# Layernorm sums moved into the loops before them, and transposes evacuated by ScalarE alone

### What does this kernel compute?

```python
def _ffn(x, weight, bias):            # both operands quantized in blocks of 32
    xq, xs = _mx_quantize(x)          # scale = max|block| / 7.5, nearest value of a 6-bit grid
    wq, ws = _mx_quantize(weight)
    return (xq * xs) @ (wq * ws).T + bias

def _retention(X):                    # 8 heads of 128, causal decay, per-head normalization
    scores = q @ k.T / sqrt(DH) * decay
    ret = scores @ v
    return (ret - mean) * rsqrt(var + 1e-6)

x = x + 0.5 * _ffn(_layernorm(x))
x = x + (silu(_layernorm(x) @ W_G) * _retention(_layernorm(x))) @ W_O
x = x + 0.5 * _ffn(_layernorm(x))
```

### What does the change do?

The sums of the layernorm after FFN 1 are issued inside the loop of FFN 1, each chunk once its residual addition has ended (two chunks after the loop). Those of the layernorm ahead of FFN 2 are issued inside the W_O loop. The separate passes are gone; `ln_tail` stays where it was. In the stage that transposes the normalized rows, the copies out of PSUM alternated between ScalarE and VectorE; now ScalarE does all of them, as in the other uses of `transpose_1024`.

```diff
-        def ln_chunk(src3d, rc, gate_ld=None):
+        def ln_chunk(src3d, rc, gate_ld=None, gate_v=None):
             if gate_ld is not None:
                 c.wait("scalar", "ld", gate_ld)
+            if gate_v is not None:
+                c.wait("scalar", "v", gate_v)
...
-        def transpose_1024(src_bf, dst_fn, alt=False):
+        def transpose_1024(src_bf, dst_fn):
             t0 = c.cnt["t"]
             s0 = c.cnt["s"]
-            v0 = c.cnt["v"]
             for kc in range(KC):
                 pt = pt0 if kc % 2 == 0 else pt1
-                if not alt:
-                    c.wait("tensor", "s", s0 + kc - 1)
-                elif kc % 2 == 0:
-                    c.wait("tensor", "s", s0 + kc // 2)
-                else:
-                    c.wait("tensor", "v", v0 + (kc - 1) // 2)
+                c.wait("tensor", "s", s0 + kc - 1)
                 c.op("tensor", "transpose", pt[:],
                      src_bf[:, kc * 128:(kc + 1) * 128], id_sb).inc("t")
-                if alt and kc % 2 == 1:
-                    c.wait("vector", "t", t0 + kc + 1)
-                    c.op("vector", "tensor_copy", dst_fn(kc), pt[:]).inc("v")
-                else:
-                    c.wait("scalar", "t", t0 + kc + 1)
-                    c.op("scalar", "copy", dst_fn(kc), pt[:]).inc("s")
+                c.wait("scalar", "t", t0 + kc + 1)
+                c.op("scalar", "copy", dst_fn(kc), pt[:]).inc("s")
...
             if not build_wdt:
-                for rc in range(RC):
-                    ln_chunk(x_sb, rc)
+                if not ln_hoisted:
+                    for rc in range(RC):
+                        ln_chunk(x_sb, rc)
                 ln_tail(EPS_LN)
...
                 if rc >= 2:
                     ffn_evac(rc - 2)
+                    if ln_next:
+                        ln_chunk(x_sb, rc - 2, gate_v=ev_done[rc - 2])
...
             ffn_evac(RC - 1)
+            if ln_next:
+                ln_chunk(x_sb, RC - 2, gate_v=ev_done[RC - 2])
+                ln_chunk(x_sb, RC - 1, gate_v=ev_done[RC - 1])
...
-        for rc in range(RC):
-            ln_chunk(x_sb, rc)
         ln_tail(EPS_LN)
...
                            lambda kc, rr=rc: tt_sb[:, kc, rr * 128:(rr + 1) * 128],
-                           alt=True)
...
             wo_ev.append(c.cnt["v"])
+            ln_chunk(x_sb, rc, gate_v=wo_ev[-1])
```

More of the change, by code:

```diff
@@ L321, in q_B2, with ffn_sublayer @@
             return c.cnt["v"]
-        def transpose_1024(src_bf, dst_fn, alt=False):
+        def transpose_1024(src_bf, dst_fn):
             t0 = c.cnt["t"]
             s0 = c.cnt["s"]
-            v0 = c.cnt["v"]
             for kc in range(KC):
                 pt = pt0 if kc % 2 == 0 else pt1
-                if not alt:
-                    c.wait("tensor", "s", s0 + kc - 1)
-                elif kc % 2 == 0:
-                    c.wait("tensor", "s", s0 + kc // 2)
-                else:
-                    c.wait("tensor", "v", v0 + (kc - 1) // 2)
+                c.wait("tensor", "s", s0 + kc - 1)
                 c.op("tensor", "transpose", pt[:],
                      src_bf[:, kc * 128:(kc + 1) * 128], id_sb).inc("t")
-                if alt and kc % 2 == 1:
-                    c.wait("vector", "t", t0 + kc + 1)
-                    c.op("vector", "tensor_copy", dst_fn(kc), pt[:]).inc("v")
-                else:
-                    c.wait("scalar", "t", t0 + kc + 1)
-                    c.op("scalar", "copy", dst_fn(kc), pt[:]).inc("s")
+                c.wait("scalar", "t", t0 + kc + 1)
+                c.op("scalar", "copy", dst_fn(kc), pt[:]).inc("s")
             return c.cnt["s"]
-        def ffn_sublayer(build_wdt, emit_out=False):
+        def ffn_sublayer(build_wdt, emit_out=False, ln_hoisted=False,
+                         ln_next=False):
             if not build_wdt:
-                for rc in range(RC):
-                    ln_chunk(x_sb, rc)
+                if not ln_hoisted:
+                    for rc in range(RC):
+                        ln_chunk(x_sb, rc)
                 ln_tail(EPS_LN)
@@ L501, in ffn_sublayer @@
             ffn_evac(RC - 1)
-        ffn_sublayer(build_wdt=True)
+            if ln_next:
+                ln_chunk(x_sb, RC - 2, gate_v=ev_done[RC - 2])
+                ln_chunk(x_sb, RC - 1, gate_v=ev_done[RC - 1])
+        ffn_sublayer(build_wdt=True, ln_next=True)
         c.fence()
@@ L543, in emit @@
             transpose_1024(t2row_sb[rc % 2],
-                           lambda kc, rr=rc: tt_sb[:, kc, rr * 128:(rr + 1) * 128],
-                           alt=True)
+                           lambda kc, rr=rc: tt_sb[:, kc, rr * 128:(rr + 1) * 128])
             t2tr.append(c.cnt["t"])
@@ L854, in emit @@
             return
-        ffn_sublayer(build_wdt=False, emit_out=True)
+        ffn_sublayer(build_wdt=False, emit_out=True,
+                     ln_hoisted=True)
         c.wait("gpsimd", "g")
```

### What does the profiler show before the change?

How to read it: one execution, slowest core, us unless ns; L and a number is a source line. 1 busy time by engine, 2 the same in 40 slices (tenths; PEclk the granted TensorE clock), 3 DMA queues, 4 the chain that set the end, 5 groups by cost and what they waited for, 6 DMA issues and landing times.

```text
span 1821.8 us, 15211 instructions; the slowest of 8 cores (1815.1 to 1821.8 us)
## 1 busy us (share of the span) xinstructions
PE 811.0 (45%) x3834; PEld 354.0 (19%) x3904; DVE 1004.1 (55%) x1353; ACT 524.6 (29%) x1350; POOL 29.7 (2%) x53
## 2 busy tenths in 40 slices
PE   0001144454432356849594555544428304444445
PEld 0000011111111122324242222322213101111111
DVE  2998888888822333330105445544432158888884
ACT  0445222222254200003234444444420542222220
POOL 0000000000000100000000000000001000000000
PEclk9999966666565578879897777677668756666666
DMA  7100100000001354540200000000033300000000
GB/s 232 35 23 1 46 0 0 0 1 0 0 0 69 136 178 139 171 139 24 70 1 1 1 1 1 1 1 1 1 101 120 103 0 24 23 24 35 23 24 35
DMA packets 19043, 81.27 MB, mean 45 GB/s; under 512 B 2192, under 2 KB 2192, under 8 KB 16656
## 3 DMA queue, kind: packets, MB, share of 16 engines
q1 hardware_dynamic: 11904, 53.02, 9.1%
q0 software_dynamic: 7056, 27.27, 4.2%
HBM read 61.41 MB, written 18.87 MB: 44 GB/s over the span
## 4 chain that ended last, share of the span: by engine, by line
PE 40%; DVE 28%; issue 12%; ACT 12%; DMA 6%; SPq 1%; DVEq 1%; ACTq 0%; POOL 0%; POOLq 0%
PE psc L60 32%; DVE arena L60 28%; ACT arena L60 11%; PE pbig L60 4%; PE pt L60 3%; DMA arena<-wo 1%; DMA arena<-wq 1%; DMA arena<-wf 1%; DMA arena<-wv 1%; DMA arena<-wk 1%; SPq L60 1%; DMA arena<-wg 1%; DVEq L68 1%; ACTq L68 0%; DMA xspill<-arena 0%
## 5 line engine op out<-in xcount | busy, mean ns | idle before, releaser
L60 PE MATMUL psc<-arena 128*128 128x512 bf16 (+1 forms) x2170 | 631.0, 443 | 148.7 <-DVE arena L60 129.0
L60 PE MATMUL pt<-arena 128*128 128x128 bf16 x576 | 131.0, 263 | 852.2 <-ACT arena L60 590.4
L60 PEld LDWEIGHTS psc<-arena 128*128 128x128 bf16 (+1 forms) x2240 | 226.5, 107 | 494.9 <-issue 336.9
L60 DVE TENSOR_SCALAR arena<-arena 128x1024 f32<-128x1024 f32 (+4 forms) x348 | 169.2, 506 | 173.3 <-ACT arena L60 152.2
L60 DVE TENSOR_TENSOR arena<-arena 128x1024 f32<-128x1024 f32 (+2 forms) x220 | 249.5, 1134 | 24.5 <-DVE arena L60 2.1
L60 DVE SCALAR_TENSOR_TENSOR arena<-arena 128x1024 f32<-128x1024 f32 (+3 forms) x211 | 240.4, 1139 | 29.4 <-ACT arena L60 7.9
L60 PEld LDWEIGHTS pt<-arena 128*128 128x128 bf16 x576 | 59.7, 104 | 933.7 <-issue 920.8
L60 ACT ACTIVATE arena<-arena 128x1024 f32<-128x1024 f32 (+2 forms) x187 | 184.2, 986 | 145.4 <-DVE arena L60 136.3
L60 ACT CAST arena<-psc 128x512 bf16<-128x512 f32 (+1 forms) x224 | 105.8, 495 | 288.4 <-DMA arena<-wg 191.2
L60 ACT CAST arena<-arena 128x1024 int32<-128x1024 f32 x40 | 41.8, 1044 | 501.9 <-DVE arena L60 501.9
L60 DVE TENSOR_TENSOR arena<-psc,arena 128x128 bf16<-128x128 f32 (+1 forms) x192 | 81.0, 424 | 188.6 <-PE psc L60 159.3
(11 more groups left out here) (15 smaller groups left out, 134.0 us busy)
## 6 DMA issues: line engine op xcount, KB each, us to landing
arena<-x SPq DMA_DIRECT2D x4, 2048.0 KB, 21.4
xspill<-arena POOLq DMA_DIRECT2D x16, 512.0 KB, 3.6
arena<-qsc SPq DMA_DIRECT2D x8, 1024.0 KB, 5.6
arena<-ksc SPq DMA_DIRECT2D x8, 1024.0 KB, 5.8
arena<-xspill POOLq DMA_DIRECT2D x16, 512.0 KB, 4.2
out<-arena POOLq DMA_DIRECT2D x16, 512.0 KB, 3.1
arena<-wf SPq DMA_DIRECT2D x8, 512.0 KB, 4.0
arena<-wq SPq DMA_DIRECT2D x8, 512.0 KB, 4.4
```

The costliest lines, as they stand in the source:

```text
L60: inst = getattr(getattr(self.nc, eng), name)(*a, **k)
```

### How fast was the old version?

| | |
|---|---|
| time, median of 3 runs | 1825.9 us (1822.42 to 1899.17) |
| the profiled execution | 1823.33 us, span 1821.8 us |
| busy: TensorE, VectorE, ScalarE | 811.0, 1004.1, 524.6 us |
| FFN 1 loop, one iteration | about 19.4 us; VectorE's residual addition ends at 411.1, ScalarE's next cast starts at 417.2 us |
| stretch 540 to 560 us | TensorE and VectorE 0.00 us busy, ScalarE 18.24 |
| stretch 600 to 620 us (transposes) | TensorE 7.98, VectorE 8.10, ScalarE 5.30 us busy |
| stretch 1400 to 1420 us (W_O) | TensorE 19.89 us busy at granted clock 1.00, ScalarE 0.00 |
| stretch 1440 to 1460 us | TensorE and VectorE 0.00 us busy, ScalarE 18.53 |

### Did it help?

Run time went down by 4.5%.

The changed kernel takes 1740.6 us (median of 9 runs, 1737.49 to 1760.03) against 1824.3 us of the kernel before (median of the 10 runs beside it). The ratio is 0.9552, 95% interval 0.9524 to 0.9579: 4.5% faster, 83.7 us. Some executions of any of these kernels take longer, with a lower granted clock on some cores (one of the kernel before took 1899.17 us), and the ratios and intervals leave those out. The spans of the eight cores lie between 1729.1 and 1737.0 us.

The account below looks back on a forecast made before the run. The prediction held that in all three places one engine works while the others wait. Savings of 37 + 32 + 14 = 83 us off 1823 to 1826 us gave 1742 us, range 1731 to 1762.

Parts of the forecast that it names:

- Sums after FFN 1: After FFN 1: ScalarE's 39.9 us of sums move into the loop's idle time, 2.5 us stay exposed; 37 us saved.
- Sums after W_O: Between W_O's last addition and VectorE's first reduction: about 12 us, weight reload now exposed, in place of 43.8; 32 us saved.
- Transposes: Transposes of normalized rows: with copies on ScalarE, VectorE's scaling runs ahead, saving fifteen times 0.94 us, 14 us.
- The way to no gain: Both loops: ScalarE's in-order queue delays 32 steps by 2.5 us, 80 us, transposes' 14 lost; about 1825 us; within 2%: 0.03.

### Why was the prediction right?

The prediction was 1742 us (range 1731 to 1762) and the time is 1740.6. The main cause of the gain is that ScalarE's sums for the layernorm, 2.48 us a chunk, moved from two stages in which every other engine waited into loops in which ScalarE was idle. With the changed kernel otherwise as it is, putting them back after FFN 1 alone cost 36.3 us, putting them back after the W_O loop alone cost 31.0 us, 67.3 of the 83.7 us. The remaining part is the transposes of the normalized rows: with the copies out of PSUM alternating again between ScalarE and VectorE, and nothing else put back, the kernel took 1756.25 us, 15.6 us more. The three parts sum to 82.9 us, so they add, and 0.8 us stay open. That the forecast came within 2 us has some luck in it: by these runs two parts were forecast about 1 us too high and the third 1.6 us too low, and the errors cancel.

**Sums after FFN 1, predicted 37 us.** Right: 36.3 with them put back, 37.5 in the trace. The step that carried it was the claim that the 13.3 us for which ScalarE idled before its cast had room for 2.5 us. The trace after has the sums directly behind the residual addition and 3.54 us of idle time left. With every chunk summed twice, 1.06 us were left and the loop was no longer. The room was less than the 13.3 us suggest: about 7.2 of them pass before the addition has ended (at 411.1 us, the cast starting at 417.2), and a sum cannot start earlier. The forecast did not count this; the 6 us that remain were enough. Nor does VectorE alone set that loop: every other iteration is 21.5 us long in place of 19.4 and has VectorE waiting 2.6 us for TensorE.

**Sums after W_O, predicted 32 us.** Right: 31.0 with them put back, 32.4 in the trace. The 39.7 us of sums go, less 2.5 us for the last chunk and 4.8 us of the reload of the quantized weight, which used to run beside the sums and which VectorE now waits for. With the sums back in a pass of their own the reload was hidden again. Of the 4.8 us some 2.5 come from the fence, which holds the reload until the last chunk's sums have ended; that is an estimate from the two issue times (0.4 us after the last addition before, 2.9 after), and no run issued it earlier. From the end of the last addition to the first reduction of FFN 2 the prediction counted about 12 us; it is 11.5 (1377.1 to 1388.6). The reload took 8.50 us. The Trainium skill, "DMA: Bandwidth & Descriptors", section "Anatomy of one DMA — SWDGE (gpsimd) path", fits 2.0 us plus bytes over 436 GB/s for transfers issued by GpSimd; for 2 MB that is an estimate of 6.8 us, and this transfer, issued by SyncE, took 8.50 by the trace.

**Transposes, predicted 14 us.** Right in mechanism and size: 15.6 us with the alternating copies put back, 14.8 in the trace. The claim was that VectorE's scaling of the next chunk stood behind VectorE's own copies out of PSUM, so that TensorE waited 1.31 us once a chunk, and that moving the copies to ScalarE lets it run ahead. A chunk took 4.0 us before and 3.07 after; fifteen times the difference is 14 us. It was tested without moving the copies. With the scaling queued before the alternating copies the kernel took 1748.7 us, because TensorE's second transpose then waited for it through the shared count; with that wait loosened too it took 1739.7 us, with half of the copies still on VectorE. Order, with a wait that lets it count, gives the whole gain. The Trainium skill says on the page "PSUM — Partial Sum Buffer", under "Engine vs sequencer instructions", that ScalarE's and VectorE's queues are strict first in, first out; the traces agree, since the scaling starts only behind the copies queued ahead of it (once each 4.0 us, TensorE waiting 1.31 us), and that wait is gone where it is queued first.

**The way to no gain, predicted 1825 us.** The rival was that ScalarE's queue, in order, would hand 2.5 us to every cast and every step of the W_O loop. By its own terms, 69 us of sums gained, 80 lost and the 14 of the transposes given up, it comes to about 1836 us and not to the 1825 it states. It did not happen, because in the FFN 1 loop the sums wait for an addition that ends 6 us before the cast is due, and because in the W_O loop 2.5 us are less than TensorE's 3.56 us a chunk. When the sums of both loops were doubled, the kernel took 27.0 us more (1767.62 us), not 80. The FFN 1 loop kept its length. In the W_O loop ScalarE needed 4.96 us a chunk, but TensorE and VectorE went on at their pace, since nothing there waits for a sum; ScalarE's sums ended 28.3 us after the last addition in place of 2.5. So the rival fails in the W_O loop for a second reason that the forecast did not name: what does not fit there is paid once, at the fence. What a cast would lose if the sums in the FFN 1 loop did not fit was not run.

### What carries over to other kernels?

A stage in which one engine is busy and the rest show nothing can be moved into the loop that makes its input, if that loop finishes the input piece by piece. Price it by the idle time that this engine has in that loop after its input is ready (here 6 us of the 13.3), and by the pace of the loop's slowest engine. Ask also what in the loop waits for the moved work: where nothing does, an excess is paid once at its end. Add what the old stage was hiding, here 4.8 us of a transfer. Before giving an engine's work to another, see whether one instruction merely stands behind others in its queue, and when an instruction is moved ahead, look for waits on a shared count that now include it: one such wait held back 9.0 us here (1748.7 against 1739.7 us).

### What did the runs show of the hardware that was not expected?

The alternating copies cost nothing by themselves. In the variant in which the scaling is queued ahead of the alternating copies and no transpose waits for it without need, pairs of transposes follow at about 0.74 us in the middle of a chunk, against 0.77 with all copies on ScalarE, and this makes up for the scaling (0.86 us for the pair beside it): both kernels have a period of 3.07 to 3.08 us. VectorE's copy of a 128x128 tile out of PSUM takes 0.22 to 0.23 us, ScalarE's 0.27.

TensorE's granted clock was 1.00, its 2.4 GHz level, in the W_O loop from 1340 to 1380 us, with ScalarE summing beside it for 13 to 14 of each 20 us, and all 256 matmuls took 56.97 us against 56.91 before. ScalarE's reads and writes of SBUF beside a saturated TensorE cost it nothing that can be seen.
